# Linear attention with decay: key factors moved into the weights, transposes begun earlier, decays and outputs in halves

## The edit

Keys are no longer multiplied by their factor. The factor is multiplied with beta into `weigh` (128 x 16), which GpSimd puts on the decays and VectorE on the weights of the states. So the transposes wait only for the biases. Their banks 0 to 3 were those of the projections. The subtraction for the exponents runs before the key factor is known; the mask, the exponential, the decays' product, the weighted keys, the scores' product and the wait for it in the outputs each come in two halves (the two sequences). Scores are four tiles behind the transposes instead of two. ScalarE takes the exponential of the row sums after tile 5's squares instead of after all. The chain of states is cut around the two halves of the scores' product. Apart from the attention, the loads for layer 2 are issued only after the first combining product of the experts.

```diff
+        weigh = sb("weigh", [P, TT, H])
...
-                pool.wait_ge(s["dt_exp"], 1)
-                pool.wait_ge(s["qkv_biased"], 4)
-                pool.tensor_tensor(dt[:], dt[:], over(beta[:], P, 3), ALU.mult).then_inc(s["decay_ready"], 1)
+
+                def grow_queries(c):
+                    four = slice(4 * c, 4 * c + 4)
+                    pool.wait_ge(s["qt_copied"], 4 * c + 4)
+                    pool.tensor_tensor(qg[:, four], qkt[:, four, 0], ecr[:, four], ALU.mult).then_inc(s["qg_ready"], 1)
+
                 pool.wait_ge(s["row_exp"], 1)
-                for part in range(2):
-                    four = slice(4 * part, 4 * part + 4)
-                    pool.wait_ge(s["qt_copied"], 4 * part + 4)
-                    pool.tensor_tensor(qg[:, four], qkt[:, four, 0], ecr[:, four], ALU.mult).then_inc(s["qg_ready"], 1)
+                grow_queries(0)
+                pool.wait_ge(s["weigh_ready"], 1)
+                for c in range(NCH):
+                    four = slice(4 * c, 4 * c + 4)
+                    pool.wait_ge(s["dt_exp"], c + 1)
+                    pool.tensor_tensor(dt[:, four], dt[:, four], over(weigh[:, four], P, 3), ALU.mult
+                                       ).then_inc(s["decay_ready"], 1)
+                grow_queries(1)
 
             @block.tensor
             def _(pe):
@@ -1426,7 +1434,16 @@
                             last = pe.matmul(k.bank[:, 4 + n, :], k.ones[:], la_tri[:, 2 * n:2 * n + 2].rearrange(
                                 "p t h q -> p (t h q)"), start=True, stop=True)
                         last.then_inc(s["row_ready"], 1)
-                pe.wait_ge(s["k_normed"], 1)
+
+                def turn(t):
+                    if t < 4:
+                        pe.wait_ge(s["qkv_biased"], TT - 1 + t // 2)
+                    else:
+                        pe.wait_ge(s["qt_copied"], t - 3)
+                    for a in range(2):
+                        for h in range(H):
+                            last = pe.transpose(k.bank[:, t % 4, tile(2 * a + h)], qkv[:, t, a, h, :], k.ident[:])
+                    last.then_inc(s["qk_turned"], 1)
 
                 def scores(t):
                     pe.wait_ge(s["qt_copied"], t + 1)
@@ -1435,29 +1452,25 @@
                                          qkt[:, t, 1, h, :], qkt[:, t, 0, h, :], start=True, stop=True)
                     last.then_inc(s["st_ready"], 1)
 
-                for t in range(TT):
-                    if t >= 4:
-                        pe.wait_ge(s["qt_copied"], t - 3)
-                    for a in range(2):
-                        for h in range(H):
-                            last = pe.transpose(k.bank[:, t % 4, tile(2 * a + h)], qkv[:, t, a, h, :], k.ident[:])
-                    last.then_inc(s["qk_turned"], 1)
-                    if t == 2:
-                        pe.wait_ge(s["dt_ready"], 1)
-                        pe.wait_ge(s["row_exp"], 1)
-                    if t >= 2:
-                        scores(t - 2)
-                scores(TT - 2)
-                scores(TT - 1)
-                pe.wait_ge(s["kw_ready"], 1)
+                for t in range(4):
+                    turn(t)
+                pe.wait_ge(s["dt_read"], 1)
+                pe.wait_ge(s["row_exp"], 1)
+                for t in range(4, TT):
+                    turn(t)
+                    scores(t - 4)
+                for t in range(4, TT):
+                    scores(t)
                 for t in range(TT - 1):
+                    if t % 4 == 0:
+                        pe.wait_ge(s["kw_ready"], t // 4 + 1)
                     for h in range(H):
                         last = pe.matmul(k.bank[:, t // 2, (t % 2 * 2 + h) * P:(t % 2 * 2 + h + 1) * P],
                                          kw[:, t, h, :], qkv[:, t, 2, h, :], start=True, stop=True)
                     if t % 2 or t == TT - 2:
                         last.then_inc(s["delta_ready"], 1)
-                pe.wait_ge(s["attn_ready"], 1)
                 for c in range(NCH):
+                    pe.wait_ge(s["attn_ready"], c + 1)
                     pe.wait_ge(s["qg_ready"], c + 1)
                     for t in range(4 * c, 4 * c + 4):
                         if t:
@@ -1481,27 +1494,41 @@
                 act.activation(zt[:, 1, :, 0:H], zt[:, 0, :, 0:H], ACT.Ln).then_inc(s["z_ln"], 1)
                 act.wait_ge(s["alpha_ready"], 1)
                 act.activation(la[:], zt[:, 0, :, H:2 * H], ACT.Ln, bias=k.eps[:, 3:4]).then_inc(s["alpha_ln"], 1)
-                for t in range(TT):
+
+                def square_keys(t):
                     act.wait_ge(s["qkv_biased"], t + 1)
                     for h in range(H):
-                        last = act.activation(sq[:], qkv[:, t, 1, h, :], ACT.Square, accum_out=rn[:, t, h:h + 1])
-                        step.link(act, last)
+                        step.link(act, act.activation(sq[:], qkv[:, t, 1, h, :], ACT.Square,
+                                                      accum_out=rn[:, t, h:h + 1]))
+
+                def copy_turned(t):
+                    act.wait_ge(s["qk_turned"], t + 1)
+                    act.activation(qkt[:, t].rearrange("p a h q -> p (a h q)"), k.bank[:, t % 4, :], ACT.Identity
+                                   ).then_inc(s["qt_copied"], 1)
+
+                for t in range(6):
+                    square_keys(t)
+                act.wait_ge(s["row_ready"], 1)
+                act.activation(ecr[:].rearrange("p t h q -> p (t h q)"), k.bank[:, 4:8, :].rearrange(
+                    "p n q -> p (n q)"), ACT.Exp).then_inc(s["row_exp"], 1)
+                for t in range(6, TT):
+                    square_keys(t)
                 act.sem_inc(s["k_squared"], 1)
+                act.wait_ge(s["to_end_ready"], 1)
+                act.activation(te[:], te[:], ACT.Exp).then_inc(s["to_end_exp"], 1)
+                for t in range(4):
+                    copy_turned(t)
                 act.wait_ge(s["k_sum_ready"], 1)
                 step.link(act, act.activation(rn[:], rn[:], ACT.Ln, scale=65536.0))
                 act.activation(rn[:], rn[:], ACT.Exp, scale=-0.5).then_inc(s["k_rn_ready"], 1)
-                act.wait_ge(s["row_ready"], 1)
-                act.activation(ecr[:].rearrange("p t h q -> p (t h q)"), k.bank[:, 4:8, :].rearrange(
-                    "p n q -> p (n q)"), ACT.Exp).then_inc(s["row_exp"], 1)
-                act.wait_ge(s["to_end_ready"], 1)
-                act.activation(te[:], te[:], ACT.Exp).then_inc(s["to_end_exp"], 1)
-                act.wait_ge(s["dt_ready"], 1)
-                act.activation(dt[:].rearrange("p t h q -> p (t h q)"), dt[:].rearrange("p t h q -> p (t h q)"),
-                               ACT.Exp).then_inc(s["dt_exp"], 1)
-                for t in range(TT):
-                    act.wait_ge(s["qk_turned"], t + 1)
-                    act.activation(qkt[:, t].rearrange("p a h q -> p (a h q)"), k.bank[:, t % 4, :], ACT.Identity
-                                   ).then_inc(s["qt_copied"], 1)
+                copy_turned(4)
+                copy_turned(5)
+                for c in range(NCH):
+                    some = dt[:, 4 * c:4 * c + 4].rearrange("p t h q -> p (t h q)")
+                    act.wait_ge(s["dt_ready"], c + 1)
+                    act.activation(some, some, ACT.Exp).then_inc(s["dt_exp"], 1)
+                copy_turned(6)
+                copy_turned(7)
 
             @block.vector
             def _(dve):
@@ -1538,38 +1565,54 @@
                                 ).then_inc(s["gates_ready"], 1)
                 for t in range(4, TT):
                     add_bias(t)
-                dve.wait_ge(s["k_squared"], 1)
-                dve.tensor_scalar(rn[:], rn[:], 1.0e-24, None, ALU.max).then_inc(s["k_sum_ready"], 1)
                 dve.wait_ge(s["row_exp"], 1)
                 dve.wait_ge(s["gates_ready"], 1)
                 dve.wait_ge(s["const_ready"], 1)
                 dve.tensor_tensor(te[:].rearrange("p t h -> p (t h)"), banks(4)[:, :, P - 1],
                                   cla[:].rearrange("p t h -> p (t h)"), ALU.subtract).then_inc(s["to_end_ready"], 1)
+                dve.tensor_tensor(all_of(dt), banks(4), each(cla[:]), ALU.subtract).then_inc(s["dt_read"], 1)
+                dve.wait_ge(s["k_squared"], 1)
+                dve.tensor_scalar(rn[:], rn[:], 1.0e-24, None, ALU.max).then_inc(s["k_sum_ready"], 1)
+                dve.wait_ge(s["dt_read"], 1)
+                for c in range(NCH):
+                    some = all_of(dt)[:, 4 * H * c:4 * H * (c + 1)]
+                    dve.tensor_tensor(some, some, over(late[:], 4 * H), ALU.add).then_inc(s["dt_ready"], 1)
                 dve.wait_ge(s["k_rn_ready"], 1)
-                step.link(dve, dve.tensor_scalar(rn[:], rn[:], 256.0, None, ALU.mult))
-                keys = qkv[:, :, 1]
-                dve.tensor_tensor(keys, keys, over(rn[:], P, 3), ALU.mult).then_inc(s["k_normed"], 1)
```

(57 more changed lines are left out.)

## What the kernel has to compute

```python
k = k / jnp.maximum(jnp.linalg.norm(k, axis=-1, keepdims=True), 1e-12)
alpha_val = jax.nn.sigmoid(x @ Walpha + balpha).reshape(B, T, H, 1)
beta = jax.nn.softplus(x @ Wbeta + bbeta).reshape(B, T, H, 1)
...
cla = jnp.cumsum(jnp.log(ch(ap) + 1e-06), axis=3)
decay = jnp.exp(cla - jnp.swapaxes(cla, -1, -2))
decay = jnp.where(causal, decay, 0.0)
attn = jnp.einsum('bnhcd,bnhed->bnhce', qc, kc) * jnp.swapaxes(bc, -1, -2) * decay
y_local = jnp.einsum('bnhce,bnhed->bnhcd', attn, vc)
chunk_decay = jnp.exp(cla)
cla_end = cla[:, :, :, -1:, :]
total_decay = jnp.exp(cla_end)
decay_to_end = jnp.exp(cla_end - cla)
kw = kc * bc * decay_to_end
delta = jnp.einsum('bnhcd,bnhce->bnhde', vc, kw)

def step(state, inp):
    q_i, yloc_i, cd_i, td_i, d_i = inp
    y_glob = jnp.einsum('bhce,bhde->bhcd', q_i, state) * cd_i
    new_state = state * td_i + d_i
    return (new_state, y_glob + yloc_i)
```

## Baseline

| | before |
|---|---|
| median of 3 runs | 1703.43 us (1700.31 to 1710.92) |
| profiled execution, time | 1701.9 us |
| its span | 1700.2 us |
| PE busy over the span | 1531.0 us (90%) |
| DVE busy | 989.6 us (58%) |
| ACT busy | 813.3 us (48%) |
| POOL busy | 366.9 us (22%) |
| PE busy in 370.00 to 402.00 us (projections) | 30.20 of 32.00 us |
| PE busy in 402.00 to 437.00 us (the part the change acts on) | 20.96 of 35.00 us |

### Its profile

The page is one execution under the profiler, slowest core; times in us unless marked ns, Lnnn a source line. Parts: engine busy times, 40 slices in busy tenths (PEclk is TensorE's granted clock), DMA queues, the critical chain, the costliest instruction groups (busy, mean ns, idle before and its releaser), DMA issues. The chain is left out here.

```text
span 1700.2 us, 26912 instructions
## 1 busy us (share of the span) xinstructions
PE 1531.0 (90%) x8961; PEld 1238.4 (73%) x8962; DVE 989.6 (58%) x2347; ACT 813.3 (48%) x1781; POOL 366.9 (22%) x401
## 2 busy tenths in 40 slices
PE   8999999997638999777969998989999999999997
PEld 7687566875527999665627776867888898888665
DVE  4477272344665654334384345567777777777576
ACT  4677141433324555322765353346655565555443
POOL 3300000212056666574002121230000000000000
PEclk8999988998858999888989998999999999999899
DMA  3000040143525655532001025320000000000200
GB/s 136 14 13 1 5 154 10 47 108 68 232 91 154 187 187 186 168 104 67 1 0 38 19 66 130 96 81 20 20 19 0 19 19 19 3 15 0 49 0 25
DMA packets 56170, 109.32 MB, mean 64 GB/s; under 512 B 9937, under 2 KB 37457, under 8 KB 54458
## 3 DMA queue, kind: packets, MB, share of 16 engines
q1 hardware_dynamic: 45874, 82.10, 15.1%
q0 software_dynamic: 9168, 25.05, 5.2%
q10 hardware_dynamic: 1040, 1.05, 0.2%
HBM read 89.39 MB, written 18.78 MB: 64 GB/s over the span
## 5 line engine op out<-in xcount | busy, mean ns | idle before, releaser
L1842 POOL DMA_INDIRECT h_modulated<-l1f_rows,ln_rstd x127 | 119.8, 943 | 61.3 <-PE bank L1909 54.6
L3017 ACT ACTIVATE l_mem<-bank 128x129 f32<-128x129 f32 x240 | 66.4, 278 | 115.0 <-PE bank L2843 115.0
L2733 POOL COPY l_sg<-l_keys 128x512 f32<-128x512 f32 x32 | 24.7, 771 | 376.2 <-DVE l_keys L3130 376.2
L1929 PE MATMUL bank<-l1f_up,l1f_wt 128*128 128x192 f32 x508 | 105.1, 330 | 0.0
L2843 PE MATMUL bank<-l_dr,l_nkt 128*128 128x129 f32 x480 | 99.9, 293 | 1.4 <-DVE l_dr L3175 0.9
L2855 PE MATMUL bank<-l_mem,l_sg 128*128 128x129 f32 x480 | 95.4, 290 | 1.9 <-ACT l_mem L3017 0.5
L2756 PE MATMUL bank<-h_modulated,l_wo 128*128 128x128 f32 x512 | 92.1, 283 | 0.6 <-DVE h_modulated L3114 0.6
L3175 DVE SCALAR_TENSOR_TENSOR l_dr<-bank,l_inv,l_v 128x128 f32<-128x128 f32 x240 | 84.3, 351 | 8.7 <-DVE l_inv L3172 0.2
L1929 PEld LDWEIGHTS bank<-l1f_up,l1f_wt 128*128 128x128 f32 x508 | 80.9, 193 | 0.1
L2843 PEld LDWEIGHTS bank<-l_dr,l_nkt 128*128 128x128 f32 x480 | 71.4, 190 | 12.3 <-DVE l_dr L3175 11.3
L2855 PEld LDWEIGHTS bank<-l_mem,l_sg 128*128 128x128 f32 x480 | 71.9, 191 | 10.4 <-ACT l_mem L3017 3.9
(11 more groups left out here) (631 smaller groups left out, 4317.8 us busy)
## 6 DMA issues: line engine op xcount, KB each, us to landing
l1f_y_rows<-h_modulated SPq DMA_DIRECT2D x127, 128.0 KB, 1.9
l1f_up<-in_l1f_up SPq DMA_DIRECT2D x8, 1536.0 KB
l_w<-in_l_w SPq DMA_DIRECT2D x9, 768.0 KB, 4.3
l1f_down<-in_l1f_down SPq DMA_DIRECT2D x4, 1536.0 KB, 21.8
wmod<-in_wmod SPq DMA_DIRECT2D x3, 1536.0 KB, 11.7
l2e_w<-in_l2f_win SPq DMA_DIRECT2D x14, 256.0 KB, 2.8
l_w<-in_l_wqk SPq DMA_DIRECT2D x8, 256.0 KB, 2.8
l0m_w<-in_l0f_win SPq DMA_DIRECT2D x8, 256.0 KB, 2.7
```

The source lines that it names most:

```text
L1842: pool.indirect_dma_start(xg[:, i % GETS], None, table, bass.IndirectOffsetOnAxis(ap=listing[:, ORDER[i]:ORDER[i] + 1], axis=0)).then_inc( ...
L1929: last = pe.matmul(k.bank[:, UP + i % 2, 0:2 * F], xt[:, i % 2, b], of_owner(up, i)[:, :, b, :], start=(b == 0), stop=(b == DB - 1))
L3017: act.activation(mem[:, a, (n + 1) % 2, 0:W1], k.bank[:, MEM + a, 0:W1], ACT.Identity).then_inc(s["mem_copied"], 1)
```

## Timing with the edit

New time over old: 0.9899, so faster.

| | before | after |
|---|---|---|
| median | 1704.35 us (4 runs) | 1687.32 us (4 runs) |
| ratio to before, 95% interval | | 0.9899 [0.987, 0.9928] |
| the changed kernel measured once more | 1703.74 us | 1689.99 us, ratio 0.9911 [0.9888, 0.9934] |
| profiled execution: span | 1700.2 us | 1685.0 us |
| end of last bias to end of last addition ("the stage") | 39.77 us | 23.59 us |

The kernel is 1% faster. The total scatters by several microseconds from run to run, the stage by 1 us where it was profiled again (see the experiments), so most of what follows is read from the stage. It begins where the last bias is added (401.19 us before, 403.99 + 0.96 = 404.95 us after).

A forecast was written before the change was run, and what follows sets the result against it. The prediction took a chain of waits between engines to bound the stage: its end at about 421.5 instead of 441.0 us gives 19.5 us, less about 1.5 for waits, hence 1685.5 us, range 1679 to 1694.

The forecast's parts named there:

- The stage is a chain of waits: Last bias to last addition, 401.2 to 441.0 us: no engine busy throughout, work hops between VectorE, ScalarE and TensorE.
- the rest follows as a whole: Behind the last addition to the residual stream: everything is shifted as a whole by the stage's gain.
- two pauses of TensorE: TensorE idle 7.10 us before the transposes and 4.52 us before the outputs in the kernel before.
- TensorE is slow behind its pauses: Transposes 0.235 and outputs 0.275 us a record after pauses, against 0.117 for increments; outputs then counted at 0.117.
- The sum: Stage after: weighted keys to 408.5, copies near 409, increments to 413, outputs to 420, last addition to about 421.5 us.
- an allowance of 1.5 us: About 1.5 us taken off the 19.5 us gain for waits between engines that the sum leaves out.
- Nothing counted for the later issue of layer 2's loads: Later loads free the first gather, but GpSimd's issue paces the 64 gathers, so no gain was counted.
- The way to the other side: TensorE pauses among halves, some 88 records up to 0.15 us slower; late loads delay layer 2: about 1706 us.

The follow-up runs named there:

- GpSimd's products in turn: Changed kernel with GpSimd's four products ordered first-half decays, first-half queries, second-half decays, second-half queries: stage 20.80 us, ratio 0.9891 [0.9866, 0.9916].

## Review

### Why the prediction was right

The main cause of the measured gain: the chain between the last bias and the last addition to the residual stream became shorter, from 39.8 to 23.6 us, by waits taken out of TensorE's way and by the full clock that TensorE keeps without them. TensorE stands still for 10.3 us less in this stage and is busy for 5.9 us less. Together that is 16.2 us, against 17.0 us between the medians and 13.8 us when both kernels were measured again.

- **The stage is a chain of waits, and the rest follows as a whole.** Right. Both parts of the change were needed. With the product of keys put back alone the stage took 27.9 us, with the halves undone alone (masks, exponential, decays' product, weighted keys and scores' product as one instruction each again) 33.1 us, against 23.6 with both. With the other part in place the halves are the bigger one, which the prediction did not say.
- **A link that the prediction left out.** It named two pauses of TensorE, before the transposes and before the outputs. There was a third, 4.22 us before the scores, since ScalarE copied the transposed tiles only behind the exponential of the decays, for which it had waited 6.72 us. Late transposes were therefore not all that held the scores back. With the key product put back, and ScalarE's new order kept, the increments still start about 5 us sooner behind the last bias than in the kernel before. What this order brings by itself in the changed kernel was not measured.
- **TensorE is slow behind its pauses and would not be any more.** Right, and for the outputs shown apart from the waits. Records cost 0.235 and 0.275 us behind pauses of 7.1 and 4.5 us, at a granted clock of 0.74 over the stage, and 0.13 to 0.16 us in the same groups of the changed kernel at 1.00, that is at 2.4 GHz throughout. With the first and the last of the three pauses of the kernel before filled by unused products the stage went from 39.8 to 37.2 us, all of it in the outputs: fast transposes gained nothing, as the scores began no sooner. With both pauses of the kernel without halves filled it went from 33.1 to 29.1 us.
- **The sum.** Predicted were 20.3 us from the last bias to the end (401.2 to 421.5), and with an allowance of 1.5 us 21.8 us; measured were 23.6 us. The term that was mis-sized is VectorE's: masks and weighted keys were put at 2.29 us each and took 4.53 and 5.65 us, 5.6 us more. GpSimd's products of two tensors ran at the same time, and VectorE stood still until each was done. With these products cut to 8 of 128 columns, the two pairs took 2.49 and 2.46 us and the stage 19.95 us, close to the 20.3 us of the sum without the allowance. Of the 3.3 us that the sum lacks, 2.7 are there when the increments end, 14.5 us behind the last bias instead of 11.8. Nearly all the rest is a second, small miss: the first half of the scores' product, which was to be done by then, ended 0.6 us later, and the outputs waited 0.69 us. The outputs and the last addition took 7.0 and 1.4 us, as predicted. (The sum has some slack in it: its increments would end at 409 + 3.3 = 412.3, and it writes 413.)
- **The total is closer than the sum.** The forecast of 1685.5 us was 18 us less than before; the median is 1687.3 us, and the medians lie 17.0 and, measured again, 13.8 us apart. The two profiled runs differ by +3.8, +1.9 and -4.7 us outside the stage, so that the forecast came within 2 us of the total is in part luck.
- **The rule behind it.** The second mask ended 1.08 us behind GpSimd's product, nearly a whole mask's work (1.23 us alone): almost nothing of it had been done meanwhile. With that GpSimd product moved behind the others, the two masks took 2.36 us. The scores' product, which has one operand in PSUM, took 1.22 us for a half right beside a GpSimd product. The Trainium skill, "SBUF — State Buffer", section "Who interferes with whom", says that a VectorE instruction with two inputs in SBUF and a GpSimd instruction that reads SBUF contend, and that the contention is an exclusive lock; by that rule, the trace agrees.
- **Nothing counted for the later issue of layer 2's loads.** Right within what can be measured: alone on the kernel before, the late loads gave a ratio of 1.0004 [0.998, 1.0028], and the change without them 0.9902 against 0.9899.
- **The way to the other side.** The slower outcome of about 1706 us needed TensorE to pause among the halves long enough to be slow behind it. The longest pause left in the stage is 1.5 us, and the granted clock is 1.00.

### What to carry to other kernels

Where several engines pass one piece of work around, cut it so that the slowest chain's last link can start on a half, and ask what a pause of TensorE costs besides the wait: the slow records behind it count where the next engine waits for them (the outputs here, 2.6 us) and not where it waits for something else (the transposes). Look also at the order of an engine that is hardly busy: ScalarE held up the scores by taking an exponential that had to wait ahead of copies that could have been made. Before two engines are set to work side by side, look at the operands: here a VectorE instruction with both inputs in SBUF and a GpSimd product of SBUF operands did not overlap, so order GpSimd's instructions by what is needed first and put them beside VectorE's PSUM work; here that order alone was worth 2.8 us of a stage of 23.6.

### What had not been expected of the hardware

A tiny instruction can be held up as long as a big one. In the kernel without halves, VectorE's product of 128 x 16 elements took 2.34 us beside a GpSimd product, where it takes 0.16 us alone: it began at 405.72 and ended at 408.06, GpSimd's product at 408.03.

The total scatters by more than the differences sought here, and part of that goes with TensorE's clock in code that no kernel changes. The last bias ended anywhere from 401.0 to 408.4 us in the profiles. The stretches from 240 to 280 us show it, for the kernel without halves but with filled pauses (the granted clock is the last number but two):

```profile
240.00:260.00 20.00, 20.00 (x113) 18.80 (x111) 13.06 (x26) 8.23 (x13) 0.00 (x0) 0.68 0.00 0
260.00:280.00 20.00, 17.99 (x81) 14.42 (x82) 7.16 (x21) 2.57 (x4) 0.67 (x1) 0.72 0.01 2
```

and for the kernel with GpSimd's products in turn:

```profile
240.00:260.00 20.00, 20.00 (x99) 18.33 (x97) 13.09 (x26) 8.26 (x13) 0.00 (x0) 0.63 0.00 0
260.00:280.00 20.00, 20.00 (x90) 16.84 (x90) 4.81 (x18) 1.20 (x2) 0.00 (x0) 0.60 0.01 1
```

The code is the same, the granted clock is lower in the second (0.63 and 0.60 against 0.68 and 0.72), and it is 4.0 us behind at the next load that both issue (283.89 and 287.90 us). What decides it was not tried.
